# Transfers, a unit matrix made on chip, and new orders at the start of a four-layer transformer kernel

### Which function is being tuned?

```python
ln = layernorm
x = x + window(ctx, ln(x))             # scores ln(x) @ W_a @ ctx.T, masked to a window, softmax * gauss,
                                       # tanh([context, ln(x)] @ W_c.T)
x = x + experts0(ln(x))                # 8 experts 128 -> 512 -> 128, Gelu, top 2; layernorm of r + out, gamma, beta
x = x + heads(ln(x), ctx, tau, fside)  # 16 heads of 8, softmax over 120 keys
x = x + gated(ln(x))                   # 16 small gated experts, top 2, and a shared one
x = x + heads(ln(x), ctx, tau, fside)
x = x + experts2(ln(x))                # 8 experts, Relu, top 2
x = x + heads(ln(x), ctx, tau, fside)
x = x + experts3(ln(x))                # 8 experts, Gelu, top 2
```

### What does the change do?

The transfers: keys' matrix `waT` and the context of sample 0 come as one strided transfer of ScalarE's queue, behind the lengths; the context of sample 1 comes last of that queue, and `wcT` alone in SyncE's. The unit matrix is no longer loaded, but made by an iota on GpSimd and a comparison on VectorE. The first layer's eight experts are eight transfers (before, the last four were two). `small` is split, and its second part, the biases of the first heads, `keyrows` and `b2_2` are issued behind experts. Waits and semaphores follow these splits. The calls of all engines stand in new orders, most of all in the window stage and in both samples of the first experts; later layers get similar exchanges, which are cut here. Fillers are 32 before the first hidden product in the new order (39 before), and there is one more `warm` later. The first Gelu's table is no longer called up by a call of its own; such a call now stands among later Gelus, and the call for Exp's table stands ahead of the last attention of sample 1 and no longer in the gated stage.

```diff
@@ -56,7 +56,7 @@
 TAU_AT = KEYROWS["tau"].start + KEYS - 1
 GATED, GATED_N = columns(("geT", CH1 * P), ("upT", CH1 * P), ("dnT", CH1 * P))
 MOE_N = 2 * E8 * HID
-MOE0_FROM = (0, 1, 2, 3, 4, 6, E8)
+MOE0_FROM = tuple(range(E8 + 1))
 
 
 def build(nc, t, out):
@@ -87,7 +87,9 @@
         gated_w = sb("gated_w", [P, GATED_N])
         moeA = sb("moeA", [P, MOE_N])
         moeB = sb("moeB", [P, MOE_N])
-        ident = first[:, FIRST["ident"]]
+        diagonal = sb("diagonal", [P, P], I32)
+        ident_buf = sb("ident_buf", [P, P])
+        ident = ident_buf[:, :]
         ctxT = first[:, FIRST["ctxT"]]
         tau_columns = keyrows[:, TAU_AT:TAU_AT + G]
...
@@ -253,31 +255,37 @@
         def load(queue, buf, name, lo, hi, done):
             queue.dma_start(buf[:, lo:hi], t[name][:, lo:hi]).then_inc(s[done], 16)
 
+        def biases_landed(engine, w):
+            engine.wait_ge(s["biases_in0" if w == 0 else f"heads_in{w}"], 16)
+
         block = ctx.enter_context(nc.Block())
 
 
         @block.sync
         def _(sp):
             sp.dma_start(tok(x, 0), tok(t["x"], 0)).then_inc(s["x_in0"], 16)
-            load(sp, first, "first", FIRST["waT"].start, FIRST["wcT"].stop, "wa_in")
-            sp.dma_start(lens_i[:, :], t["lens"]).then_inc(s["lens_in"], 16)
+            load(sp, first, "first", FIRST["wcT"].start, FIRST["wcT"].stop, "wc_in")
             sp.dma_start(tok(x, 1), tok(t["x"], 1)).then_inc(s["x_in1"], 16)
-            load(sp, heads[0], "heads0", HEADS["wk"].start, HEADS_N, "heads_in0")
+            load(sp, heads[0], "heads0", HEADS["wk"].start, HEADS["wvT"].stop, "heads_in0")
             expert = MOE_N // E8
 
             def experts_in(n):
                 load(sp, moeA, "moe0", MOE0_FROM[n] * expert, MOE0_FROM[n + 1] * expert, f"moe0_in{n}")
 
             experts_in(0)
-            sp.dma_start(small[:, :], t["small"]).then_inc(s["small_in"], 16)
+            load(sp, small, "small", 0, SMALL["b1_0"].stop, "small_in")
             experts_in(1)
+            sp.wait_ge(s["b2_zeroed"], 2)
+            sp.dma_start(b2_0[0:E8, :], t["b2_0"]).then_inc(s["b2_in0"], 16)
+            for n in range(2, 4):
+                experts_in(n)
+            load(sp, small, "small", SMALL["gamma"].start, SMALL_N, "later_small_in")
+            for n in range(4, len(MOE0_FROM) - 1):
+                experts_in(n)
+            load(sp, heads[0], "heads0", HEADS["bv"].start, HEADS_N, "biases_in0")
             load(sp, keyrows, "keyrows", TAU_AT, KEYROWS_N, "keyrows_in")
             load(sp, keyrows, "keyrows", 0, GK, "keyrows_in")
-            sp.wait_ge(s["b2_zeroed"], 2)
-            sp.dma_start(b2_0[0:E8, :], t["b2_0"]).then_inc(s["b2_in"], 16)
-            sp.dma_start(b2_2[0:E8, :], t["b2_2"]).then_inc(s["b2_in"], 16)
-            for n in range(2, len(MOE0_FROM) - 1):
-                experts_in(n)
+            sp.dma_start(b2_2[0:E8, :], t["b2_2"]).then_inc(s["b2_in2"], 16)
             load(sp, heads[0], "heads0", HEADS["wq"].start, HEADS["wq"].stop, "wq_in0")
 
             def wo_in(w):
@@ -303,6 +311,7 @@
 
         @block.gpsimd
         def _(pool):
+            pool.iota(diagonal[:, :], pattern=[[1, P]], base=0, channel_multiplier=-1).then_inc(s["diagonal_ready"], 1)
             pool.memset(half[:, :], -0.5).then_inc(s["half_ready"], 1)
             pool.memset(b2_0[:, :], 0.0).then_inc(s["b2_zeroed"], 1)
             pool.memset(b2_2[:, :], 0.0).then_inc(s["b2_zeroed"], 1)
@@ -348,7 +357,7 @@
             def heads_bias(w, g):
                 a = turn_a(w, g)
                 pool.wait_ge(s["xq_ready"], a + 1)
-                pool.wait_ge(s[f"heads_in{w}"], 16)
+                biases_landed(pool, w)
                 pool.tensor_tensor(tok(x, g), tok(x, g), head_w(w, "bo"), ALU.add).then_inc(s["bias_added"], 1)
 
             def experts_root(i, g):
@@ -477,8 +485,15 @@
 
         @block.scalar
         def _(act):
-            load(act, first, "first", FIRST["ctxT"].start, FIRST["ident"].stop, "ctx_in")
+            act.dma_start(lens_i[:, :], t["lens"]).then_inc(s["lens_in"], 16)
+            pieces = slice(0, 2 * FIRST["ctxT"].start)
+
+            def waT_and_contexts(buf):
+                return buf[:, pieces].rearrange("p (a c) -> p a c", a=2)[:, :, 0:P]
+
+            act.dma_start(waT_and_contexts(first), waT_and_contexts(t["first"])).then_inc(s["wa_in"], 16)
             load(act, first, "first", FIRST["iota"].start, FIRST_N, "places_in")
+            load(act, first, "first", FIRST["ctxT"].start + P, FIRST["ctxT"].stop, "ctx_in")
 
             def copy_out(dst, src, done):
                 act.activation(dst, src, ACT.Copy).then_inc(s[done], 1)
@@ -586,8 +601,8 @@
                 act.wait_ge(s["h_ps"], n + 1)
                 if n >= 2:
                     act.wait_ge(s["y_ps"], n - 1)
-                if n == 0 and k == 0:
-                    act.wait_ge(s["small_in"], 16)
+                if k == 0 and e == 0 and g == 0 and i < 3:
+                    act.wait_ge(s["later_small_in" if i else "small_in"], 16)
                 if i == 3:
                     act.activation(dst[:, :], bank, ACT.Gelu).then_inc(s["h_ready"], 1)
                     return
@@ -605,64 +620,64 @@
                     act.wait_ge(s["up_ready"], n - 1)
                 act.activation(silu[:, (n % 2) * 2 * P:(n % 2 + 1) * 2 * P], psH[:, c % 2, 0:2 * P], ACT.Tanh, scale=0.5).then_inc(s["silu_ready"], 1)
 
-            window_gauss(0)
             window_front(0)
             window_keys(0)
-            window_gauss(1)
+            window_gauss(0)
             window_exp(0)
             window_keys(1)
             window_values()
-            window_front(1)
+            window_gauss(1)
             window_align(0)
             window_tanh(0)
+            window_front(1)
...
@@ -790,6 +803,8 @@
             dve.memset(ones[:, :, :], 0.0).then_inc(s["zeroed"], 1)
             for g in range(G):
                 dve.memset(combT[g][:, :], 0.0).then_inc(s["zeroed"], 1)
+            dve.wait_ge(s["diagonal_ready"], 1)
+            dve.tensor_scalar(ident, diagonal[:, :], 0.0, None, ALU.is_equal).then_inc(s["ident_ready"], 1)
             dve.wait_ge(s["zeroed"], 3 + G)
...
@@ -1008,47 +1026,48 @@
                 dve.tensor_tensor(x_of(g), x_of(g), ps_y, ALU.add).then_inc(s["f1_done"], 1)
                 dve.wait_ge(s["f1_done"], g + 1)
 
+            key_blocks()
             window_stats(0)
-            key_blocks()
             window_apply(0)
             window_tables()
             window_mask(0)
+            window_shift(0)
             window_gauss(0)
-            window_shift(0)
+            window_align(0)
             window_stats(1)
             window_apply(1)
...
@@ -1198,8 +1216,9 @@
                 return pe.matmul(o, l, r, start=start, stop=stop)
 
             def window_keys(g):
-                pe.wait_ge(s["ctx_in"], 16)
                 pe.wait_ge(s["wa_in"], 16)
+                if g:
+                    pe.wait_ge(s["ctx_in"], 16)
                 cols = slice(g * KEYS, (g + 1) * KEYS)
                 mm(ps_wa[g], first[:, FIRST["waT"]], ctxT[:, cols]).then_inc(s["wa_ps"], 1)
 
...
                 pe.transpose(psH[:, 1, 0:P], still[:, :], ident)
 
             def window_front(g):
-                pe.wait_ge(s["ctx_in"], 16)
+                pe.wait_ge(s["ident_ready"], 1)
                 pe.wait_ge(s["xw_ready"], g + 1)
                 pe.transpose(ps_sum[g], tok(xw, g), ident).then_inc(s["xwT_ps"], 1)
 
             def window_values():
+                pe.wait_ge(s["wc_in"], 16)
                 pe.wait_ge(s["wa_in"], 16)
                 pe.wait_ge(s["ctx_in"], 16)
...
@@ -1451,157 +1471,162 @@
             for _ in range(8):
                 warm(-1)
             window_front(0)
-            for _ in range(7):
+            window_keys(0)
+            for _ in range(2):
                 keep_busy()
-            window_keys(0)
+            window_scores(0)
+            window_mix_x(0)
             window_keys(1)
+            window_values()
+            for _ in range(8):
+                keep_busy()
+            window_align(0)
             for _ in range(5):
                 keep_busy()
-            window_scores(0)
-            window_values()
-            window_mix_x(0)
-            for _ in range(9):
-                keep_busy()
+            window_mix(0)
             window_front(1)
-            for _ in range(2):
-                keep_busy()
-            window_align(0)
-            keep_busy()
+            keys(0)
             window_scores(1)
-            window_mix(0)
-            keys(0)
             values(0)
-            window_mix_x(1)
-            for _ in range(3):
-                keep_busy()
-            window_align(1)
-            for _ in range(3):
+            for _ in range(5):
                 keep_busy()
             experts_front(0, 0)
-            keep_busy()
+            for _ in range(4):
+                keep_busy()
+            for k in range(4):
```

(255 more changed lines are left out.)

284 lines of the change are left out of this document (143 added, 141 removed).

### What does the profiler show before the change?

The page is one execution under the profiler, slowest core; times in us unless marked ns, Lnnn a source line. Parts: engine busy times, 40 slices in busy tenths (PEclk is TensorE's granted clock), DMA queues, the critical chain, the costliest instruction groups (busy, mean ns, idle before and its releaser), DMA issues.

```text
span 166.1 us, 4917 instructions; the slowest of 8 cores (165.0 to 166.1 us)
## 1 busy us (share of the span) xinstructions
PE 158.8 (96%) x1861; PEld 148.6 (89%) x1861; DVE 84.9 (51%) x272; ACT 88.7 (53%) x243; POOL 41.2 (25%) x124
## 2 busy tenths in 40 slices
PE   7999999999998899997999999999999999999994
PEld 7888999999976788896899999999999999999993
DVE  3694135344637796878665635354444463532221
ACT  3477468664695148045456374654477637634231
POOL 8123405561005742142015700160001320012000
PEclk9999999999999999999999999999999999999999
DMA  4899999969967981000000000000000000000000
GB/s 108 218 248 334 352 306 362 316 209 346 304 260 260 359 323 77 6 0 0 4 0 4 0 4 0 4 2 0 4 0 6 0 4 0 4 0 16 0 4 16
DMA packets 4230, 18.52 MB, mean 111 GB/s; under 512 B 736, under 2 KB 2288, under 8 KB 3568
## 3 DMA queue, kind: packets, MB, share of 16 engines
q1 hardware_dynamic: 3920, 17.97, 33.0%
q10 hardware_dynamic: 288, 0.25, 0.6%
HBM read 18.09 MB, written 0.13 MB: 110 GB/s over the span
## 4 chain that ended last, share of the span: by engine, by line
PE 73%; DMA 7%; DVE 6%; SPq 5%; ACT 3%; issue 3%; POOL 1%; DVEq 0%; ACTq 0%; POOLq 0%
PE psH L1198 28%; PE psY L1198 23%; PE psS L1198 19%; DMA moeA<-in_moe 7%; SPq L254 3%; DVE m_pad L903 3%; ACT probs L545 2%; PE psH L1437 1%; PE psM L1198 1%; ACT L545 1%; SPq L272 1%; DVE rden L912 1%; ACT hT L596 1%; DVE gated_h L996 1%; PE psS L1282 1%
## 5 line engine op out<-in xcount | busy, mean ns | idle before, releaser
L596 ACT ACTIVATE hT<-psH,small 128x128 f32<-128x128 f32 x128 | 37.3, 372 | 22.6 <-PE psH L1198 21.6
L1198 PE MATMUL psH<-xnT,moeA 128*128 128x128 f32 x256 | 36.4, 278 | 0.2 <-DMA moeA<-in_moe 0.2
L1198 PEld LDWEIGHTS psH<-xnT,moeA 128*128 128x128 f32 x256 | 32.2, 192 | 0.7 <-DMA moeA<-in_moe 0.6
L1198 PE MATMUL psY<-moeA,hT 128*128 128x128 f32 x224 | 32.2, 279 | 0.2 <-ACT hT L596 0.2
L1198 PEld LDWEIGHTS psY<-moeA,hT 128*128 128x128 f32 x224 | 28.2, 192 | 1.2 <-ACT hT L596 0.4
L965 DVE SCALAR_TENSOR_TENSOR x<-psY,comb,x 128x128 f32<-128x128 f32 x28 | 9.8, 350 | 22.8 <-PE psY L1198 15.2
L1198 PE MATMUL psH<-xnT,moeB 128*128 128x128 f32 x128 | 19.2, 280 | 0.0
L340 POOL TENSOR_TENSOR rstd_experts<-mv_experts,half 128x1 f32<-128x1 f32 x8 | 4.5, 558 | 56.4 <-DVE mv_experts L807 56.4
L1198 PE MATMUL psY<-moeB,hT 128*128 128x128 f32 x128 | 18.1, 277 | 0.0
L592 ACT ACTIVATE hT<-psH 128x512 f32<-128x512 f32 x16 | 9.5, 597 | 14.5 <-PE psH L1198 12.1
L1198 PEld LDWEIGHTS psH<-xnT,moeB 128*128 128x128 f32 x128 | 16.6, 192 | 0.6
(11 more groups left out here) (175 smaller groups left out, 245.6 us busy)
## 6 DMA issues: line engine op xcount, KB each, us to landing
moeB<-in_moe SPq DMA_DIRECT2D x1, 4096.0 KB, 17.4
moeA<-in_moe SPq DMA_DIRECT2D x1, 4096.0 KB, 17.1
moeA<-in_moe SPq DMA_DIRECT2D x4, 512.0 KB, 9.5
moeA<-in_moe SPq DMA_DIRECT2D x2, 1024.0 KB, 13.0
gated_w<-in_gated SPq DMA_DIRECT2D x1, 1920.0 KB, 19.7
heads<-in_heads SPq DMA_DIRECT2D x3, 516.0 KB, 13.4
heads<-in_heads SPq DMA_DIRECT2D x3, 256.0 KB, 14.5
first<-in_first SPq DMA_DIRECT2D x1, 192.0 KB, 4.1
```

The source lines that it names most:

```text
L596: last = act.activation(dst[:, cols], bank[:, cols], ACT.Relu if i == 2 else ACT.Gelu, bias=b1)
L1198: return pe.matmul(o, l, r, start=start, stop=stop)
```

### What were the times without the change?

| what | value |
|---|---|
| time of the profiled execution | 167.93 us |
| span of its slowest core (core 2) | 166.1 us |
| TensorE matmul busy | 158.8 us (96%) |
| VectorE, ScalarE, GpSimd busy | 84.9, 88.7, 41.2 us |
| granted TensorE clock | full speed in all 40 slices |
| positions and lengths release VectorE | 5.76 us |
| first expert's `hidden` starts | 13.84 us |
| read from HBM | 18.09 MB |

### What was expected?

The prediction took TensorE to bound the kernel, busy 158.8 of 166.1 us. Its sum was 167.94 - 0.65 (start) - 0.2 (moeA) - 0.5 (new orders) + 0.1 (filler) = 166.7 us, range 165.3 to 168.2.

### Faster or slower?

The edit cost 2.2% of the run time.

The changed kernel takes 171.68 us (median of 4 runs, 171.43 to 171.87); the kernel before, beside it, 167.99. The ratio is 1.0215, with a 95% interval of 1.0183 to 1.0247: slower by 3.7 us. One of the four executions of the kernel before, at 191.63 us, fell in the chip's slower state and is left out of the ratio.

What follows compares the result with a forecast made beforehand.

Steps and rivals of the forecast that it cites:

- the positions, the experts, keyrows and the biases: New transfers: positions near 5.7 us as before, experts 4 and 5 earlier, keyrows and biases near 23, needed after 30.
- The new order has both first: Window stage, sample 0: mask and keys' product come first, so the scores' shift starts about 0.65 us earlier.
- the later Gelu table: Rival at the first output expert: held 0.6 us; with the later biases 170.1 us, no separate chance given.
- the later biases: Rival at the first attention: keys and queries stall 1.6 us; with the Gelu table 170.1 us, no separate chance.
- The gain at the start: Before the first expert: it starts 0.85 us earlier, of which about 0.65 us stays.
- The shift of sample 0: VectorE in the window stage: scores shifted near 6.95 us instead of 7.61, once the mask is done.
- The first expert: End of the window stage: first expert expected at 13.0 us instead of 13.84.
- the seven fillers ahead of the keys' product: TensorE in the window stage: the keys' product was taken up late behind them, shift only at 7.61 us.
- The new orders behind the first expert: After the experts start: shorter waits, the longest 0.5 us each for probs and q_shift; gain given 0.5 us.
- one more filler: Added TensorE work behind the start: costs 0.1 us.
- the same matmuls in other orders: Behind the start and the experts' landings: the matmuls stay the same and only their orders change.
- TensorE's wait of 0.2 us for moeA: At experts 4 and 5: sent one by one they land earlier, and the 0.2 us wait goes.

### Why was the prediction wrong?

It said 166.7 us, 0.7% faster, within 165.3 to 168.2; measured are 171.68 us, 2.15% slower.

**Main cause: one late transfer, in front of which TensorE stood.** The change sends the context of sample 1 (56 KB) as the fourth and last transfer of ScalarE's queue; before, it came with the first (184 KB), which landed 3.3 us after its issue. SyncE's queue issues its large ones at that time, from 2.1 us on (320 KB for the heads, then 512 KB per expert). On the slowest core the context of sample 1 landed 8.1 us after its issue; the three ahead of it in the queue took 2.2, 4.0 and 4.2 us. On the other cores it took 5.8 to 7.7 us. TensorE, which takes its calls in order, stood idle for 3.7 us at a product of sample 1, while sample 0's weights were ready at 8.9 us and were turned at 13.5. With the window stage's old transfers put back and every new order kept, the kernel took 168.35 us: that is 3.3 of the 3.7 us. And with the new transfers kept but this one brought in on time, by holding SyncE's large ones back, the first expert started at 12.95 to 14.63 us in place of 15.5 to 18.1. That kernel still took 169.92 us, in part since its experts came later too: TensorE of its slowest core waited 1.5 us for them.

**Why it came late.** The traffic of the other queue and the short rows were tried against each other. With the same transfer at the same place, but SyncE's heads and experts held until it had landed, it took 3.7 to 4.1 us on the eight cores in place of 5.8 to 8.1. With its rows drawn out from 448 to 960 bytes it still took 6.0 to 8.3 us. And with the positions sent last in its stead, they took 5.9 to 8.5 us and the context 4.1 to 4.8. So the last transfer of this queue is late because of the other queue's traffic at the time of its issue, and not because of the size of its rows. The Trainium skill, "DMA: Bandwidth & Descriptors", section "Queues, rings and completion order", says that each DMA engine goes round the queues packet by packet; that fits these runs, though no run here shows single turns. The same page's "Specifications" set 512 bytes as the least for full rate; here the rows of 960 bytes landed no earlier than those of 448.

**The step that failed.** The prediction went through what the new transfers do to the positions, the experts, keyrows and the biases, and said nothing of the context of sample 1, though the new order of TensorE has two calls that need it ahead of sample 0's next step. So it priced that wait at nothing; it measured 3.7 us on the slowest core. Of the mask and the keys' product it said "The new order has both first", took that as a gain, and did not ask what now stands behind them. The rivals it named were the later Gelu table and the later biases; neither shows among TensorE's listed waits.

**The granted clock made it worse.** In the gap it fell to 0.50 (1.2 GHz) on the slowest core and came back only after 14 us. That core was at full pace ahead of the gap (0.48 us for two matmuls of 128x120); behind it eight fillers took 1.9 us, against 1.04 at full pace. It fell on seven of the eight cores; the one without a fall had the shortest gap (0.8 us). With the products of sample 1's context moved behind sample 0's turn, it fell on one core alone, which had a gap of 2.4 us left (mean 0.990), and the kernel took 170.0 us with the same transfers. But the record of the clock is not the whole pace: the changed kernel's core without a fall took 1.91 us for its eight fillers as well, and three cores of the kernel with those products moved took 1.7 to 1.9 us without a fall. How much of the loss is the pace alone was not measured.

**The gain at the start was half right.** The shift of sample 0 was forecast for 6.95 us and began at 7.14 (7.61 before). The first expert was forecast for 13.0 us. With the old transfers put back and the new orders kept it started at 12.6 to 13.5 on five cores, but at 14.3 to 14.6 on three, and the slowest core sets the time. The prediction had called the seven fillers ahead of the keys' product a delay. Yet without them eight later fillers took 1.3 to 1.7 us on those three cores. With them put back, eight fillers took 1.04 us on every core, and the kernel took 167.61 us in place of 168.35. So they bring TensorE to full pace early, and that step had the sign wrong for the cores that count.

**The new orders behind the first expert: gained 1.0, spent 1.0.** The prediction gave them a gain of 0.5 us, less 0.1 for one more filler. On core 0 TensorE's listed waits behind the first expert's start fell from 2.9 to 1.9 us, twice what was given (those for xqT, rden and hT, 0.3, 0.3 and 0.2, are gone, and probs fell from 0.5 to 0.3). But TensorE's busy time there rose by as much, from 145.80 to 146.78 us. The prediction took these to be the same matmuls in other orders, while three calls of sample 1 (the turn of its weights and both halves of its mix: 0.11, 0.22 and 0.22 us) had moved behind that start, and with one more filler (0.22 us) they are about 0.8 of the 1.0. From the first expert to the end core 0 took 151.56 us before and 151.58 after.

**What held.** TensorE's wait of 0.2 us for moeA, which the prediction took off the sum, went; but only core 2 of the eight had it, and two others ended within 0.1 us of that one, so in that execution it was worth 0.1 us at most. Positions released VectorE at 5.9 us, near the 5.7 assumed. With the old transfers and the seven fillers put back, the kernel took 167.61 us, 0.2% less than before (ratio 0.9965 to 0.9996): that is what the rest of this large change is worth beside them.

### What carries over to other kernels?

When a transfer is split so that one part comes sooner, ask where the other part lands, and look up each call that waits for it, above all on an engine that takes its calls in order: here a wait for 56 KB took most of the 3.7 us. A small transfer that is needed soon is better issued ahead of the other queue's large ones, or these are held back until it has landed (which had its own price here). Fillers that stand ahead of a wait are not always a delay to be cut: read on every core, not only on the profiled one, what they do to TensorE's pace.

### What did the runs show of the hardware?

- With three transfers ahead of it on ScalarE's queue (1 KB, 128 KB, and 61 or 56 KB) and transfers of 320 and 512 KB starting on SyncE's, a fourth of 56, 61 or 120 KB took up to 8.1, 8.5 and 8.3 us to land, and 5.8 at the least; with the large ones held back, the one of 56 KB took 3.7 to 4.1 us. The doubled size made no visible difference.
- The page's granted clock doesn't show the slow pace at the start. It reads 1.00 from the first instruction, while with the old transfers put back core 1 needs 1.63 us for eight fillers at 8.9 us and core 5 needs 1.04 at 7.1. In the changed kernel core 6 shows 1.00 from 0 to 18 us and needs 1.91 us for eight fillers at 10.1. A fall in the middle is shown (0.50 for over six us on core 5).
- TensorE's pace rose at different times on the cores of one run: of the eight, three with the same program and the old transfers were still at about half pace near 9 us. With seven more fillers ahead of a wait, eight fillers took 1.04 us on every core, and the kernel 0.74 us less.
